# Routing in the fourth attention: a batch normalised, ranked in one turn and scattered in the next; all slots filled with empty rows ahead

### What is the reference?

```python
def _L3_xattn_ref(Q, K, V, w_q, b_q, w_k, b_k, w_v, b_v, w_o, b_o):   # 16 heads of 16
    q, k, v = split(Q @ w_q.T + b_q), split(K @ w_k.T + b_k), split(V @ w_v.T + b_v)
    attn = softmax(einsum('bhqd,bhkd->bhqk', q, k) / sqrt(16))
    return merge(einsum('bhqk,bhkd->bhqd', attn, v)) @ w_o.T + b_o

def _L3_ffn_ref(x, gate_w, rms_w, W1, W2, W3):      # E, K = 8, 2; DM, DE = 256, 704
    y = x * rsqrt(mean(x * x) + 1e-6) * rms_w
    logits = einsum('bsd,ed->bse', y, gate_w)
    vals, idx = top_k(logits, K)
    w = softmax(vals, axis=-1)                      # the weights of the two chosen experts
    h = silu(up) * gate                             # up = y W1, gate = y W2, of each expert
    comb = sum over the two chosen experts of w * (h W3)
    return x + comb

x = x + tanh(g_xattn[3]) * _L3_xattn_ref(layernorm(x), ctx_1024, ctx_1024, ...)
x = x + tanh(g_ffn[3]) * _L3_ffn_ref(layernorm(x), ...)
```

### What was edited?

Turns drop from 14 to 12. Batch n - 3 is now normalised, turned, given its logits, its experts and its ranks in turn n (the ranks in the bank of the denominators, behind the output projection); batch n - 4 is placed and scattered in turn n. The residual update moves behind the copy of the ranks. Every region of `slots` is filled with empty rows by nine stores from device memory to device memory, queued with the attention's own weights; the eight padding stores are gone. The load of expert 7 moves behind the first row loads, and a tile counts as complete ahead of the last batch also where its expert gets no row of that batch.

```diff
-    s.turns = B + 6 if s.front else B + 2
+    s.turns = B + 4 if s.front else B + 2
...
 
 def turn_of(s, n):
 
-    return n < B, 0 <= n - 1 < B, 0 <= n - 2 < B, s.front and 0 <= n - 3 < B, s.front and 0 <= n - 4 < B, \
-        s.front and 0 <= n - 5 < B, s.front and 0 <= n - 6 < B
+    return n < B, 0 <= n - 1 < B, 0 <= n - 2 < B, s.front and 0 <= n - 3 < B, s.front and 0 <= n - 4 < B
 
 
...
+                wait_for(pe, m.sems["ranks_ready"], b - 1)
         for c in range(G):
             last = nc.tensor.matmul(PS[c * GR:(c + 1) * GR, BANK_DEN, :], s.sums, s.probsT[:, f, c, :], start=True, stop=True)
...
     def ranks(b):
         pe.wait_ge(m.sems["picked"], b + 1)
-        out = PS[:, BANK_M, TB * NE:(2 * TB + 1) * NE]
+        if b + 3 < B:
+            pe.wait_ge(s.sems["maxT_ready"], b + 4)
+        pe.wait_ge(s.sems["recip_ready"], min(KD * (b + 2) + 1, KD * B))
+        wait_for(pe, m.sems["ranks_ready"], b)
+        out = PS[:, BANK_DEN, 0:(TB + 1) * NE]
         nc.tensor.matmul(out, e.const("before"), m.picked[:, TB * NE:(2 * TB + 1) * NE], start=True, stop=False)
-        last = nc.tensor.matmul(out, e.const("ones"), m.summed[:, (TB - 1) * NE:2 * TB * NE], start=False, stop=True)
-        return last
+        nc.tensor.matmul(out, e.const("ones"), m.summed[:, (TB - 1) * NE:2 * TB * NE], start=False, stop=True)\
+            .then_inc(m.sems["ranks_psum"], 1)
 
...
@@ -682,22 +688,17 @@
 
         if not s.rope:
             banks_free()
-            if route or rank:
-                wait_for(pe, m.sems["lr_ready"], lr_turn(n - 1))
             if route:
-                turn_y(n - 4)
+                wait_for(pe, m.sems["lr_ready"], n - 3)
+                turn_y(n - 3)
             if old and not s.front:
                 project_out(n - 2, 0)
         if before:
             scores_of_keys(n - 1, 1, min(2 * n + 2, 2 * B))
         if s.rope:
             banks_free()
-        if route or rank:
-            if route:
-                last = logits(n - 4)
-            if rank:
-                last = ranks(n - 5)
-            last.then_inc(m.sems["lr_psum"], 1)
+        if route:
+            logits(n - 3)
...
-            if route or rank:
-                pe.wait_ge(m.sems["lr_ready"], lr_turn(n))
+            if route:
+                pe.wait_ge(m.sems["lr_ready"], n - 2)
             project_out(n - 2, 2)
             project_out(n - 2, 3)
+        if route:
+            ranks(n - 3)
...
+    def copy_lr(b):
+        act.wait_ge(m.sems["lr_psum"], b + 1)
+        wait_for(act, m.sems["picked"], b - 1)
+        nc.scalar.activation(m.logits[:, b % 2, :], PS[:, BANK_M, 0:TB * NE], ACT.Copy).then_inc(m.sems["lr_ready"], 1)
+
+    def copy_ranks(b):
+        act.wait_ge(m.sems["ranks_psum"], b + 1)
+        wait_for(act, m.sems["slots"], b - 1)
+        nc.scalar.activation(m.ranks[:, b % 2, :], PS[:, BANK_DEN, 0:(TB + 1) * NE], ACT.Copy).then_inc(m.sems["ranks_ready"], 1)
...
         for t in range(TB):
             nc.scalar.activation(m.y_rows[b % Y_BUFS][:, t, 0:D], e.x_all[:, b * TB + t, :], ACT.Identity,
                                  bias=m.shift[:, b % 2, t:t + 1], scale=m.scale[:, b % 2, t:t + 1]).then_inc(m.sems["y_ready"], 1)
+
+    def residual(b):
         for t in range(TB):
             tile = e.x_all[:, b * TB + t, :]
             nc.scalar.activation(tile, tile, ACT.Identity, bias=m.res_shift[:, b % 2, t:t + 1],
...
@@ -807,22 +816,21 @@
         if n + 1 < B:
             for f in range(KD):
                 query(n + 1, f)
-        if rank:
-            ratios(n - 5)
+        if route:
+            normalised(n - 3)
+            copy_yT(n - 3)
         if before:
-            if route:
-                copy_yT(n - 4)
             exponentials(n - 1, 1)
-        elif route:
-            copy_yT(n - 4)
-        if route or rank:
-            copy_lr(n)
+        if route:
+            copy_lr(n - 3)
         if now:
             copy_max(n)
         if m and n + 2 < B:
             apply_norm(n + 2)
-        if norm:
-            normalised(n - 3)
+        if route:
+            ratios(n - 3)
+            copy_ranks(n - 3)
+            residual(n - 3)
...
     def place_rows(b):
-        lr = m.logits_ranks[:, (b + 5) % 2, :]
-        dve.wait_ge(m.sems["lr_ready"], lr_turn(b + 5))
-        order.mark(dve.tensor_tensor(m.pos.rearrange("p (t n) -> p t n", n=NE), lr[:, TB * NE:2 * TB * NE].rearrange("p (t n) -> p t n", n=NE),
+        ranks = m.ranks[:, b % 2, :]
+        dve.wait_ge(m.sems["ranks_ready"], b + 1)
...
         if b == B - 1:
             order.mark(dve.tensor_copy(m.ahead, m.next))
+            order.mark(dve.scalar_tensor_tensor(m.none, ranks[:, TB * NE:], 0.0, m.region_end, ALU.is_equal, ALU.mult))
             order.settle()
-        order.mark(dve.tensor_tensor(m.next, m.next, lr[:, 2 * TB * NE:], ALU.add))
+        order.mark(dve.tensor_tensor(m.next, m.next, ranks[:, TB * NE:], ALU.add))
...
     def pick_experts(b):
-        lr = m.logits_ranks[:, b % 2, :]
-        dve.wait_ge(m.sems["lr_ready"], lr_turn(b + 4))
+        lr = m.logits[:, b % 2, :]
+        dve.wait_ge(m.sems["lr_ready"], b + 1)
...
+        wait_for(dve, m.sems["ranks_psum"], b)
         order.mark(dve.tensor_tensor(m.picked[:, TB * NE:2 * TB * NE], m.pick[:, 0, :], m.pick[:, 1, :], ALU.add))
...
     for n in range(s.turns):
-        now, before, old, norm, route, rank, place = turn_of(s, n)
+        now, before, old, route, place = turn_of(s, n)
+        last = route and n >= B + 2
+        if last:
+            norm_stats(n - 3)
+        if place:
+            shares(n - 4)
+            place_rows(n - 4)
         if now:
             maxima(n, 0)
+        if route and not last:
+            norm_stats(n - 3)
         if old:
             normalise(n - 2, 1)
+        if route:
+            norm_scales(n - 3)
         if n + 2 < B:
             stats(n + 2)
-        if norm and n >= B + 2:
-            norm_stats(n - 3)
-            norm_scales(n - 3)
-        if place:
-            place_rows(n - 6)
-        if rank:
-            pick_experts(n - 5)
         if now:
             maxima(n, 1)
         if s.rope and n + 1 < B:
@@ -1030,14 +1044,10 @@
             normalise(n - 1, 0)
         if n + 2 < B and not m:
             e.ln_apply(dve, s, n + 2)
-        if norm and n < B + 2:
-            norm_stats(n - 3)
-        if rank:
-            shares(n - 5)
+        if route:
+            pick_experts(n - 3)
         if old:
             add_out(n - 2)
-        if norm and n < B + 2:
-            norm_scales(n - 3)
...
-    def scatter(b):
+    def scatter(b, first, end):
+        if b == 0 and first == 0:
+            pool.wait_ge(m.filled, 16 * (NE + 1))
         pool.wait_ge(m.sems["slots"], b + 1)
         pool.wait_ge(m.sems["meta_ready"], b + 1)
-        for t in range(TB):
-            for c in range(2):
-                nc.gpsimd.indirect_dma_start(m.T["slots"], bass.IndirectOffsetOnAxis(m.slot_u[:, b % 2, c * TB + t:c * TB + t + 1], 0),
-                                             m.y_rows[b % Y_BUFS][:, t, :], None).then_inc(m.scattered_s[b % Y_BUFS], 16)
+        for i in range(first, end):
+            t, c = i // 2, i % 2
+            nc.gpsimd.indirect_dma_start(m.T["slots"], bass.IndirectOffsetOnAxis(m.slot_u[:, b % 2, c * TB + t:c * TB + t + 1], 0),
+                                         m.y_rows[b % Y_BUFS][:, t, :], None).then_inc(m.scattered_s[b % Y_BUFS], 16)
...
     for n in range(s.turns):
-        now, before, old, norm, route, rank, place = turn_of(s, n)
+        now, before, old, route, place = turn_of(s, n)
+        if route:
+            norm_powers(n - 3)
+        if place:
+            row_ends(n - 4)
+            scatter(n - 4, 0, 3)
         if n + 2 < B:
             xn_scales(n + 2)
-        if norm and n >= B + 2:
-            norm_powers(n - 3)
         if place:
-            if n - 6 == B - 1:
-                all_scattered(pool, m, B - 1)
-                pool.sem_inc(m.rows_here, 1)
-            scatter(n - 6)
-        if norm and n < B + 2:
-            norm_powers(n - 3)
-        if rank:
-            row_ends(n - 5)
+            scatter(n - 4, 3, 2 * TB)
         if n + 1 < B:
             add_bias(n + 1)
...
-    m.logits_ranks = c.take(2, TB * NE + (TB + 1) * NE)
+    m.logits, m.ranks = c.take(2, TB * NE), c.take(2, (TB + 1) * NE)
...
+    s.early_sync_program = fill_rows
     return m
 
 
-def lr_turn(n):
-    return n - TB + 1
+def fill_rows(sp, e, s):
+
+    m = s.front
+    for x in range(NE):
+        sp.dma_start(m.T["slots"][x * RE:(x + 1) * RE, :], m.T["trash_rows"]).then_inc(m.filled, 16)
+    sp.dma_start(m.T["slots"][NE * RE:SLOT_ROWS, :], m.T["trash_rows"][0:SLOT_ROWS - NE * RE, :]).then_inc(m.filled, 16)
...
@@ -1638,24 +1652,22 @@
     s.expert_loads = [(s.experts[:, (e + 2) % NE, :], T["L3_ffn_experts"][e]) for e in range(NE)]
     s.loads = s.expert_loads[:2]
```

(71 more changed lines are left out.)

### What did one profiled run look like?

One profiled execution on the slowest core, in us unless ns is written; L12 is line 12 of the kernel. 1 busy time (PEld: TensorE's weight loads), 2 busy tenths in 40 slices (PEclk: granted clock), 3 DMA queues, 4 the chain that ended last, 5 costly groups with the idle time before them and its releaser, 6 DMA issues. The chain is left out here.

```text
span 2850.3 us, 39393 instructions
## 1 busy us (share of the span) xinstructions
PE 2455.3 (86%) x13940; PEld 1611.6 (57%) x13940; DVE 1411.7 (50%) x3208; ACT 892.6 (31%) x2000; POOL 524.4 (18%) x443
## 2 busy tenths in 40 slices
PE   4994499999999996896999889986984499999998
PEld 2442277666666664443666665543553377777776
DVE  4896565574455554786223453336885232322322
ACT  1221155543444442331223112223543122222222
POOL 1110122243001001111322000001245211111111
PEclk9897699999999998998999759997996699999999
DMA  5000300121001002000000000002015222122121
GB/s 176 1 1 25 105 16 9 46 80 62 23 23 45 23 23 84 1 1 15 0 0 0 32 21 0 0 0 113 9 53 208 95 35 34 31 34 34 31 34 27
DMA packets 74274, 110.46 MB, mean 39 GB/s; under 512 B 11608, under 2 KB 63704, under 8 KB 72288
## 3 DMA queue, kind: packets, MB, share of 16 engines
q1 hardware_dynamic: 41184, 66.45, 6.7%
q0 software_dynamic: 16368, 26.23, 4.7%
q10 hardware_dynamic: 16560, 15.57, 1.9%
HBM read 72.41 MB, written 37.01 MB: 38 GB/s over the span
## 5 line engine op out<-in xcount | busy, mean ns | idle before, releaser
L1735 PE MATMUL PS<-mem,ctx2T 128*128 x1136 | 349.9, 461 | 2.0 <-ACT ctx2T L1798 1.1
L1735 PEld LDWEIGHTS PS<-mem,ctx2T 128*128 128x128 f32 x1136 | 211.3, 191 | 108.7 <-issue 4.2
L308 POOL TENSOR_TENSOR rstd<-var_eps,minus_half 128x4 f32<-128x4 f32 x50 | 50.8, 1016 | 891.8 <-DVE var_eps L265 505.4
L1888 DVE TENSOR_TENSOR ctx2T<-PS,ctx2T 128x352 f32<-128x352 f32 x142 | 74.5, 525 | 258.4 <-PE PS L1735 258.4
L1927 POOL DMA_INDIRECT out_x<-xnT,moe_small x71 | 110.6, 1557 | 491.7 <-ACT xnT L1812 491.7
L1757 PE MATMUL PS<-mem,moe_small 128*128 x852 | 195.7, 379 | 1.1 <-DVE moe_small L1896 1.1
L1757 PEld LDWEIGHTS PS<-mem,moe_small 128*128 128x128 f32 x852 | 156.4, 190 | 19.9 <-issue 1.4
L908 DVE RECIPROCAL mem<-PS 128x512 f32<-128x512 f32 x48 | 160.8, 3350 | 11.4 <-PE PS L599 11.4
L903 DVE TENSOR_REDUCE mem<-PS 128x32 f32<-128x2048 f32 x48 | 109.9, 2289 | 78.7 <-PE PS L561 78.7
L2561 DVE TENSOR_REDUCE moe_small<-PS 128x2 f32<-128x1024 f32 x64 | 78.5, 1226 | 140.6 <-PE PS L2209 140.6
L2370 ACT ACTIVATE mem<-PS,moe_small 128x512 f32<-128x512 f32 x128 | 86.7, 682 | 158.1 <-DVE moe_small L2561 158.1
(11 more groups left out here) (346 smaller groups left out, 4575.3 us busy)
## 6 DMA issues: line engine op xcount, KB each, us to landing
mem<-in_L_ffn_experts SPq DMA_DIRECT2D x8, 2176.0 KB, 14.2
xn<-unit_rows SPq DMA_DIRECT2D x15, 512.0 KB, 4.0
xn<-slots ACTq DMA_DIRECT2D x53, 130.0 KB, 2.1
x_all<-in_x SPq DMA_DIRECT2D x8, 512.0 KB, 10.0
mem<-unit_rows SPq DMA_DIRECT2D x8, 512.0 KB, 4.2
out_x<-x_all ACTq DMA_DIRECT2D x8, 512.0 KB, 2.9
mem<-slots ACTq DMA_DIRECT2D x18, 130.0 KB, 2.1
unit_rows<-xn SPq DMA_DIRECT2D x4, 512.0 KB, 2.8
```

The costliest lines, as they stand in the source:

```text
L1735: last = nc.tensor.matmul(PS[:, 1 + 2 * g + half, 0:HE], m.rowT[:, j % 2, k, :], w[:, :, at:at + HE], start=k == 0, stop=k == KD - 1)
```

### How long did it take before?

| what | value |
|---|---|
| time, median of 3 runs | 2850.73 us (2850.28 to 2852.23) |
| the profiled execution: its own time, its span | 2852.07 us, 2850.3 us |
| busy share of PE, DVE, ACT, POOL | 86%, 50%, 31%, 18% |
| 2137 to 2160 us (attention, last turns): PE, DVE busy, granted clock | 17.86 us, 17.76 us, 0.93 |
| 2160 to 2183 us: the same | 13.61 us, 13.07 us, 0.62 |
| 2183 to 2252 us (rest of the routing): the same | 11.96 us, 18.47 us, 0.50 |
| 2252 to 2844 us (mixture): PE busy, granted clock | 585.68 us, 1.00 |
| load of one expert's weights, 2176 KB | 14.2 us (median) |
| one indirect store of GpSimd, issue | 0.96 us, 0.30 us apart |

### What was expected?

A chain of waits before the mixture, not a busy engine, was taken to set the end. Slots at 2203, landing 2215, first matmul about 2219 instead of 2254 gave 35 us gained: 2816 us, 8 in 10 within 2806 to 2830.

### Did it help?

The edit saved 1.5% of the run time.

| | before | after |
|---|---|---|
| median of 4 runs | 2850.51 us (2843.13 to 2852.23) | 2805.22 us (2802.99 to 2806.72) |
| ratio, 95% interval | | 0.9845 (0.9826 to 0.9864) |
| span of the profiled execution | 2850.3 us | 2801.7 us |

A forecast was written before the change was run, and what follows sets the result against it.

The forecast's parts named there:

- The mixture's start sets the end: Mixture stage: one unbroken run of matmuls from 2254.0 us, so a microsecond off its start is one off the end.
- The wait for batch 4's row buffer goes: Before batch 7's normalisation: ScalarE's 15.9 us wait goes, as batch 4 is scattered two turns earlier.
- The new order in the last full turn delays batch 7's update by 5 us: Last full turn: statistics and placing precede VectorE's last division, logits need this turn's rows; estimated 5 us, statistics from 2183.
- The forecast of that path: Batch 7's routing: statistics from 2183 us, normalisation from 2187, slots at 2203 (16.9 us less about 1 for placing).
- the starting value: Batch 7's statistics in the profile before, begun at 2178.2 us, to which the estimated 5 us delay was added.
- The first row load follows batch 7's landing: Before the mixture: eight scatters and a landing take 11.5 us as before, to 2215; then a row load of 2 to 5.
- Expert 7's load met the first row load: Mixture's start: the separate expert 7 load meeting the 7.93 us first row load is removed; row load then 2 to 5.
- The padding stores go: Before the mixture: the eight padding stores are removed; no separate size was given.
- The fill lasts 65 us and hides in the stage before: Stage before the attention: some 36 MB written in some 65 us, where roughly 260 are there.
- The rival in which it lasts 465 us and TensorE waits for it: Attention's setup: fill at single store's rate, PE stalls some 200 us, 3015 us total; no own chance, slower overall 0.06.

### Why was the prediction right in direction and short in size?

The main cause of the outcome: between the last attention update and the mixture's first wide matmul TensorE has little to do (busy 14.6 of 75.8 us before), and the chain of routing work that fills this stretch shrank from 75.8 to 35.4 us. Both halves of the change are needed for it. With the new turns alone it is 52.0 us (2827.4 us for the kernel, 19.4 less than before); with everything but the turns it is 65.7 (2834.0 us, 15.4 less); together they take 40.5 us off this stretch where the two alone add to 33.9.

Point by point:

- *The mixture's start sets the end.* Right. It starts 49.6 us earlier in the trace and the span is 48.6 us shorter.
- *The wait for batch 4's row buffer goes.* Right, but it is the smaller part. With a buffer of its own for batch 7 and nothing else changed, the normalisation came 16 us sooner and the kernel took 12.8 us less. With that buffer and everything but the turns it still took 2823.6 us. The other part of what the turns gave is order: in the old turns batch 7's normalisation stood behind the logits of batch 6, and its scatter behind those of batches 5 and 6, so that it began 43.1 us after its statistics even without a wait for a buffer, against 18.5 in the kernel after. The forecast of that path was normalisation 4 us behind the statistics and slots 16 behind that; it took 4.5 and 13.7.
- *The new order in the last full turn delays batch 7's update by 5 us.* Wrong; this is the largest mis-sized term. From the attention's first matmul to batch 7's statistics the forecast was 244 us (239.2 in the trace before, and the 5); it took 233.2. Three things make up these 11 us. First, the delay isn't there: with new turns and old loads the stretch took 236.8 us, with old turns and old loads 235.9 and 236.1 in two further traces, all three at a mean granted clock of 0.92, so the new order costs less than 1 us. The forecast had added the statistics and the placing that now stand ahead of a division, and not taken off what left VectorE's list behind it; that this is why no cost shows is argued, not tested. Second, the starting value was high: the trace of the kernel before has 239.2 us at a mean granted clock of 0.90. The kernel with everything but the turns took 235.7 us at 0.90 and, with the extra buffer, 232.5 at 0.92, the same step of 3 us. That part is not the change's; what lowers the clock in one trace and not in another no run shows. Third, 3.6 us came from a wait that had not been read at all: ScalarE's first normalisation of the attention waited for all the small loads, one of which was the 1 MB store. Without that store and one load of 130 KB its wait fell from 10.6 to 7.6 us, and the statistics came 3.5 to 3.6 us sooner in all three pairs of traces at the same clock, one with and one without them (the latter with the fill, which was over by then).
- *The first row load follows batch 7's landing.* Wrong in its mechanism, and right in its time by luck. The forecast was that eight scatters and a landing take 11.5 us and the row load follows. It did come 11.5 us behind the first issue of batch 7's scatter, but it followed batch 6's rows, because the change counts an expert without new rows as complete. Batch 7's own rows took 5.5 to 10.1 us to land, where they had taken 2.4 to 3.2 before: they were now sent while expert loads were in flight, which the forecast had left out. Without the two instructions that count such an expert the load waited for batch 7 and came 15.5 us behind that issue, and the wide matmul 3.2 us later. Two misses of about 4 us cancelled.
- *Expert 7's load met the first row load.* Right: the row load took 7.9 us before, 8.2 with the turns alone, 3.4 in the kernel after, where 2 to 5 were forecast.
- *The padding stores go.* Right, but they were on no path: before, they were issued from 2224.5 to 2232.4 us and landed in 2.0 each (median), ahead of batch 7's rows at 2243.0.
- *The fill lasts 65 us and hides in the stage before.* It hides, but lasts 115 us: 36 MB at about 314 GB/s. The stage took 244.4 us with it and without. The rival in which it lasts 465 us and TensorE waits for it did not happen.

Added up in the traces: the wide matmul was forecast at 2219 us and came at 2204.4. Of these 14.6 us, 3.2 lie before the attention, where nothing was changed, 10.8 between its first matmul and batch 7's statistics, and only 0.6 between the statistics and the wide matmul (36 forecast, 35.4 measured). Over all traces the attention's first matmul lies between 1934.9 and 1940.3 us, with and without the fill.

Why the halves don't add: GpSimd waited for batch 6's rows before it sent batch 7's. With the old turns those rows had all but landed by then (1.1 us idle); with the new turns alone the wait is 12.0 us, since the rows are sent while four expert loads, 8.9 MB, are in flight. Handing that wait to SyncE is worth nothing before the turns are changed (from normalisation to scatter 25.0 and 25.3 us without and with it) and 11 us after (25.1 and 14.0).

That crowding was tested by itself. With the four loads held back until batch 4's rows had landed, these landed in 2.4 to 2.7 us instead of 7.3 to 13.7, the normalisation came 11 us sooner, and batch 6's rows then landed in 10.4 to 14.0, where GpSimd waited 9.3 us; the kernel was not clearly faster (ratio 0.9990, 0.9975 to 1.0004). In the Trainium skill, "DMA: Bandwidth & Descriptors", section "Queues, rings and completion order", each DMA engine takes turns between the queues that have work, a packet at a time. By that a small transfer shares the engines with a large one on another queue. The landing times agree; which packets went between which, no run here shows. In the Trainium skill, "Perfetto Trace Analysis", section "DMA Instruction — SWDGE (GPSIMD)", the profiler's end of such an instruction is the end of descriptor generation, not of the data's movement. The traces agree: about 1 us for every scatter, whether its rows land 2.4 or 13.7 us later.

### What carries over to other kernels?

Where a software pipeline drains, read the path of the last batch alone, step by step, from its last input to the consumer's first instruction: each step waits for the batch before it, and that queue, not the longest wait in the list, is what fewer stages take away. A wait that comes after a cheap transfer is priced by what else is in flight then: moving the bulk loads only moved the wait here, while handing it to an engine with nothing else to do took it off the path. And read the waits at the start of a stage too; where small loads and one large store share a semaphore, whoever needs the small ones waits for the large one too. Last, before a delay is added to a number from one trace, see what that number is in a second trace: here the stretch differed by 3 us between traces of kernels that do the same work in it.

### What did the runs show of the hardware?

- A copy of 36 MB within device memory ran at about 314 GB/s with the DMA engines 95% busy, and 120 us of matmul, vector and activation work beside it took the same busy time (TensorE 110.7 us against 110.5 without it).
- An indirect scatter of 128 rows of 1040 bytes lands in 2.4 to 2.7 us when little else is in flight and in 7 to 14 us beside four loads of 2.2 MB from another queue (batch 4's rows with those loads held back, and in the kernel before).
- Over the same stretch of attention work the mean granted clock was 0.90 in one trace and 0.92 in another, and the stretch took 239.2 and 236.1 us; in the middle of it, from 2040 to 2050 us, the clock was 0.66 in the first and 1.00 in the second.
